# The attention bias row is added to each token tile by GpSimd instead of VectorE

## The edit

The add of the bias row leaves VectorE. GpSimd does it as one 128x1024 float32 add, for tile `p + 1` between the two chains of tile `p`, with the waits that VectorE had.

```diff
@@ block.gpsimd
+            def add_bias(p):
+                g.wait_ge(xt_ld[p % 2], 16 * (p // 2 + 1))
+                if p == 0:
+                    g.wait_ge(bc_ld, 48)
+                    g.wait_ge(yb_ev, 4)
+                if p >= 3:
+                    g.wait_ge(xq_ev, p - 2)
+                    g.wait_ge(x1_st[p % 3], 16 * (p // 3))
+                g.tensor_tensor(out=wtile(p), in0=xtile(p), in1=bfcBC[:], op=ALU.add
+                                ).then_inc(xb_ev, 1)
+
+            add_bias(0)
             for p in range(NTK):
                 layer_stats(p, 0, h1_ev, sq1_ev, st1_ev)
+                if p + 1 < NTK:
+                    add_bias(p + 1)
                 layer_stats(p, 10, h2_ev, sq2_ev, st2_ev)
@@ block.vector, attn_residual(p)
                 v.wait_ge(xt_ld[p % 2], 16 * (p // 2 + 1))
-                if p >= 3:
-                    v.wait_ge(xq_ev, p - 2)
-                    v.wait_ge(x1_st[p % 3], 16 * (p // 3))
-                v.tensor_tensor(out=wtile(p), in0=xtile(p), in1=bfcBC[:], op=ALU.add
-                                ).then_inc(xb_ev, 1)
                 v.wait_ge(xb_ev, p + 1)
```

## What the kernel has to compute

```python
qkv = jnp.einsum('bsd,ed->bse', x, w_qkv)            # D = 1024, S = 2048, 16 sequences
q, k, v = jnp.split(qkv, 3, axis=-1)
att = jax.nn.softmax(jnp.einsum('bqd,bkd->bqk', q, k) * scaling, axis=-1)
y = jnp.einsum('bqk,bvd->bqd', att, v)               # v enters through its sum over all tokens
y = jnp.einsum('bqd,ed->bqe', y, w_fc) + b_fc        # b_fc: the bias row of the change
h = x + y
attn = layernorm(h) * gamma + beta
x = layernorm(x + attn)                              # x1, kept for the second residual
# then a feed-forward part with ternary weights and 8-bit activations:
# x1 -> quantize -> w1 -> depthwise conv over tokens -> silu -> quantize -> w2
x = layernorm(x + ffn(x))
```

## The kernel as it stood

| what | before |
|---|---|
| median of three runs | 1605.52 us |
| the profiled execution: its own time, its span | 1605.15 us, 1603.6 us |
| busy: PE, VectorE (DVE), ScalarE (ACT), GpSimd (POOL) | 87%, 80%, 68%, 16% |
| mean granted TensorE clock, median of the cores of each die | 0.960, 0.958 |
| TensorE busy from 290 to 590 us (six stretches of 50 us) | 42.5, 40.7, 42.1, 39.5, 33.3, 36.8 us |
| VectorE busy in the same stretches | 46.7, 42.8, 43.7, 42.9, 44.5, 40.5 us |
| ScalarE busy in the same stretches | 40.3, 40.2, 42.1, 42.8, 40.0, 38.4 us |
| GpSimd busy in the same stretches | 13.8, 15.2, 17.4, 19.9, 15.2, 14.3 us |

### Its profile

The page is one execution under the profiler, slowest core; times in us unless marked ns, Lnnn a source line. Parts: engine busy times, 40 slices in busy tenths (PEclk is TensorE's granted clock), DMA queues, the critical chain, the costliest instruction groups (busy, mean ns, idle before and its releaser), DMA issues.

```text
span 1603.6 us, 23316 instructions; the slowest of 8 cores (1599.6 to 1603.6 us)
## 1 busy us (share of the span) xinstructions
PE 1396.0 (87%) x6830; PEld 668.4 (42%) x6830; DVE 1282.5 (80%) x1638; ACT 1085.1 (68%) x1540; POOL 258.8 (16%) x577
## 2 busy tenths in 40 slices
PE   1897988888877765669999999989999999999987
PEld 0342343333333344434444444446744444444443
DVE  0342499988888889888998988978988988988951
ACT  0442278878888877757867867766867867877752
POOL 3000032223342332100100100100201100110021
PEclk9998899999999887889999999999999999999999
DMA  9986478755667644120111111110111120100111
GB/s 149 217 227 209 157 246 267 249 184 188 211 220 256 227 153 134 58 86 1 53 34 54 54 40 47 53 58 28 54 47 40 54 59 27 53 27 27 53 54 66
DMA packets 65838, 177.36 MB, mean 111 GB/s; under 512 B 4752, under 2 KB 29488, under 8 KB 61616
## 3 DMA queue, kind: packets, MB, share of 16 engines
q1 hardware_dynamic: 39984, 138.11, 26.5%
q0 software_dynamic: 4480, 12.58, 5.0%
q10 hardware_dynamic: 21248, 25.17, 4.4%
HBM read 146.47 MB, written 41.96 MB: 118 GB/s over the span
## 4 chain that ended last, share of the span: by engine, by line
PE 55%; DVE 19%; issue 11%; ACT 6%; DMA 4%; DVEq 3%; POOLq 1%; POOL 0%; ACTq 0%; SPq 0%
PE psy L622 23%; PE psc L597 22%; PE psc L710 2%; DVE hb L969 2%; DVE wt L919 2%; PE psy L721 2%; PE psy L696 2%; DVE xt L921 2%; PE psy L751 2%; DVE qc L930 2%; DVE hb L962 2%; DVEq L931 2%; DMA wks<-wk 2%; DVE wt L908 2%; DVE mxc L841 1%
## 5 line engine op out<-in xcount | busy, mean ns | idle before, releaser
L597 PE MATMUL psc<-xqF,tw 128*128 128x512 bf16 (+1 forms) x2560 | 485.9, 345 | 46.0 <-DVE ub L957 45.5
L622 PE MATMUL psy<-tw,hq 128*128 128x512 fp8e4 x2048 | 469.8, 382 | 0.8 <-ACT hq L1390 0.8
L597 PEld LDWEIGHTS psc<-xqF,tw 128*128 128x128 fp8e4 x2560 | 253.9, 100 | 266.4 <-issue 60.3
L622 PEld LDWEIGHTS psy<-tw,hq 128*128 128x128 f16 x2048 | 201.5, 98 | 240.0 <-issue 8.6
L710 PE MATMUL psc<-xT,GT 128*128 128x512 bf16 x1024 | 243.4, 394 | 57.2 <-ACT junk L1251 56.4
L1341 ACT ACTIVATE hb<-ub,cbcol,cws 128x512 f32<-128x512 f32 x256 | 197.2, 806 | 8.7 <-ACT ub L1319 0.7
L957 DVE TENSOR_TENSOR ub<-psc,f1bc 128x1024 f32<-128x1024 f32 (+1 forms) x160 | 161.5, 1009 | 49.8 <-PE psc L597 44.8
L1354 ACT ACTIVATE hb<-hb 128x1024 f32<-128x1024 f32 x120 | 126.6, 1055 | 102.1 <-DVE hb L969 101.4
L969 DVE SCALAR_TENSOR_TENSOR hb<-ub,cws,hb 128x512 f32<-128x512 f32 x256 | 182.8, 746 | 3.3
L962 DVE SCALAR_TENSOR_TENSOR hb<-ub,cws,hb 128x512 f32<-128x512 f32 x256 | 182.3, 744 | 0.0
L710 PEld LDWEIGHTS psc<-xT,GT 128*128 128x128 bf16 x1024 | 100.3, 101 | 189.3 <-issue 88.1
(11 more groups left out here) (122 smaller groups left out, 1339.3 us busy)
## 6 DMA issues: line engine op xcount, KB each, us to landing
sta<-w1T SPq DMA_DIRECT2D x24, 1024.0 KB, 7.3
sta<-w2T SPq DMA_DIRECT2D x24, 1024.0 KB, 8.4
xt<-x_tm SPq DMA_DIRECT2D x32, 512.0 KB, 6.8
x1s<-wt ACTq DMA_DIRECT2D x32, 512.0 KB, 3.1
rb<-x1s SPq DMA_DIRECT2D x32, 512.0 KB, 3.4
y<-rb SPq DMA_DIRECT2D x32, 512.0 KB, 2.8
xT<-x_fm POOLq DMA_DIRECT2D x16, 512.0 KB, 54.1
stb<-w1T SPq DMA_DIRECT2D x8, 1024.0 KB, 9.9
```

Of the source, the lines that this page charges most:

```text
L597: mm = t.matmul(psp[n % 2][:, a * 512:a * 512 + w], tw1[:, dc * H + c * 128:dc * H + c * 128 + 128], xqF[:, base:base + w], start=(dc == 0 ...
L622: return t.matmul(bank[:], hq[:, c * TT + sq * 128:c * TT + sq * 128 + 128], tw2[:, c * D + h * DH:c * D + (h + 1) * DH], start=False, sto ...
```

## Forecast, written ahead of the run

VectorE was taken to bound the stage: 2.3 us of blocking less 1.0 us gain is 1.3 us a tile, 40 us over 31 tiles, giving 1645 us, or 1640 us after some absorption; range 1578 to 1658 us.

## Timing with the edit

New time over old: 1.0106, so slower.

The changed kernel takes 1623.64 us (three runs, 1621.93 to 1623.99) against 1605.52 us. The ratio is 1.0106, with a 95% interval of 1.0092 to 1.012: some 17 us slower. The two medians named lie 18.1 us apart; against 1606.46 us, the median of the runs of the kernel before that went with the experiments, it is 17.2 us. Some runs show a lower granted clock on one die and take longer (with no add one took 1687.11 us, at 0.883 to 0.887 on four cores, against the median of 1578.71 us), and the ratios leave them out.

What follows compares the result with a forecast made beforehand.

Steps and rivals of the forecast that it cites:

- the size of the stall: In VectorE's critical chain: blocked for GpSimd's whole add, an estimated 2.3 us a tile over 31 tiles.
- VectorE bounds this stage: Stage of the change, 290 to 580 us: VectorE hardly waits, its largest idle time 11.8 us over 20 tiles.
- the removal gives 1.0 us a tile: On VectorE: of each removed add of 1.22 us, 1.0 us a tile counts as gain.
- the discount: Before the first affine operation: ScalarE still busy, so part of the 1.22 us saving returns as longer wait.
- the add takes 2.3 us on GpSimd: GpSimd's wide add: estimated 2.3 us by the 1.9 ratio of narrow operations, 0.29 against 0.15 us.
- the two engines exclude each other: GpSimd and VectorE: no overlap on such operations; a 0.29 us GpSimd operation took 1.17 us beside a wide VectorE one.
- every one of 31 tiles pays the whole of it: Over 31 tiles: each pays the 2.3 us block, less 1.0 us gain, net 1.3 us a tile, 40 us.
- other waits absorb some 5 us: In a few slots that wait for weight loads: some of the loss is absorbed, 1645 us becoming 1640 us.
- the add gets in between the first affine operation and the second: At VectorE's affine operations: waiting GpSimd gets in after the first, blocking VectorE for the add's 2.3 us.
- the other side: GpSimd's add runs after or beside the affine operations, then under reductions; only 31 x 1.0 us gain remains: 1574 us.

## Looking back

### Why the prediction was wrong

The forecast was 1640 us; the kernel took 1623.64 us against 1605.52 us. The main cause of the outcome is the one that was forecast: VectorE's operations with two inputs from SBUF stand still while GpSimd reads for its add, and that costs more than the saved add gives. With the add left out on both engines the kernel took 1578.71 us, so the add on GpSimd costs 45 us and its removal from VectorE gives 27.5 us; the difference is the measured loss of some 17 us. With a write of the same tile in the add's place, which reads nothing, the kernel took 1579.05 us, so the waits and the signal are not what costs. The step that failed is the size of the stall: the forecast put it at 71 us, less 5 us that other waits absorb, so 66 us, and 45 us were measured.

- That VectorE bounds this stage: right. Its operations carried the time in both directions, 27.5 us for 39.0 us of adds removed and 45 us for 52 us of stretch.
- That the removal gives 1.0 us a tile, 31 us, since ScalarE is not free earlier: nearly right in size, by luck for the most part. It gave 27.5 us, 0.86 us a tile. The forecast expected the discount as a longer wait before the first affine operation (layer norm's shift and multiplication by gamma), and that wait grew by only 2.6 us, from 11.8 to 14.4 us. More came back elsewhere: with no add VectorE waited 12.2 us for weight pieces, where it waited 3.9 us in the kernel before, and 12.2 us before the row maxima, where it waited 6.5 us.
- That the add takes 2.3 us on GpSimd, from the ratio of narrow operations: right, it takes 2.35 us. The Trainium skill, page "GPSIMD Engine Reference", section "3.1 Elementwise — side-by-side cycle accounting", has a ratio of 1.96 for an add of 2048 columns; here it is 2.35 to 1.22, 1.93.
- That the two engines exclude each other, read from a GpSimd operation of 0.29 us that took 1.17 us beside the weight rounding: right for the add, but that row is of another kind than the forecast took it for. The rounding reads one tile from SBUF, not two. It also collided with a GpSimd write (2.09 us instead of 1.29), and the same write left the two-input affine operations at 1.28 us. So the row did not show what an operation with two inputs would do.
- That every one of 31 tiles pays the whole of it, 71 us: this step failed. The first two affine operations were stretched by 46.7 + 4.1 us, and one convolution by 1.35 us: 52 us in all. A blocked operation mostly paid 2.09 us and not 2.3: it was released 0.08 us after the add began, and ended 1.10 us behind it, less than its own 1.28 us. And only 26 of the 32 adds met a wide operation that they could block. Of the last four, where VectorE's list has units of the feed-forward part, only one did. Two of them fell mainly into VectorE's idle time and one passed under a reduction. These lines of the changed kernel show one that fell into idle time (L555 is GpSimd's add, L939 a row reduction):

```profile
580.49 2.35 POOL L555 TENSOR_TENSOR wt<-xt,bfcBC 128x1024 f32<-128x1024 f32 x1
...
581.90 1.22 DVE L939 TENSOR_REDUCE qc<-wt 128x1 f32<-128x1024 f32 x1 [2.65 <-ACT wt L1287]
```

- That other waits absorb some 5 us: nearly right, 52 us of stretch cost 45 us of time. The stretched stage spent 3.5 us on weight loads where the shorter one with no add spent 12.2 us, and 8.5 us against 12.2 us before the row maxima; its wait before the first affine operation was longer, 18.8 against 14.4 us.
- That the add gets in between the first affine operation and the second: it mostly began ahead of the first, by 0.08 us. The order was as forecast only in the two tiles where the add had to wait for its tile (L928 is the first affine operation, L930 the second):

```profile
492.99 1.28 DVE L928 SCALAR_TENSOR_TENSOR wt<-wt,lnc,gammaBC 128x1024 f32<-128x1024 f32 x1
...
493.22 3.27 POOL L555 TENSOR_TENSOR wt<-xt,bfcBC 128x1024 f32<-128x1024 f32 x1 [1.35 <-DMA xt<-x_tm]
...
494.19 3.38 DVE L930 TENSOR_TENSOR xt<-xt,betaBC 128x1024 f32<-128x1024 f32 x1
```

  In this timeline of the changed kernel GpSimd waits for L928 to end (3.27 us instead of 2.35) and goes ahead of L930, which pays 2.17 us. The price is nearly the same either way.
- That the add might fall under reductions and be free (the other side, 1574 us): it did not in the change. When it was held until the second residual was done, the stall at the affine operations vanished, but the kernel took 1594.78 us, since later statistics cost some 10 us and convolutions in the last slots were stretched by 7.9 us.

The sum for VectorE nearly closes, from 180 to 700 us: 52.2 us of stretch, less 39.0 us of adds, less 32 x 0.1 us of hand-over between the add and the residual, plus 7.0 us more idle before the first affine operation and 2.0 us more before the row maxima, is +19.0 us; the spans differ by 1622.1 - 1603.6 = 18.5 us. Terms of under 1.5 us each are left out, and so are the units of the feed-forward part, fewer of which fall before 700 us in the changed kernel.

### What to carry to other kernels

Before work goes from VectorE to GpSimd, look at what VectorE runs at the moment when GpSimd comes free: here a GpSimd add of 2.35 us cost VectorE 2.09 us if an operation with two SBUF inputs was due, and nothing under reductions. Of the two places tried, the one at the instant of the signal that also releases VectorE's two-input operation was the worse, by 29 us. Count the price tile by tile from the timeline, since only the tiles where the two meet pay it, and count separately what the longer GpSimd list delays.

### What the runs showed of the hardware

- A stalled operation is recorded as busy: 3.37 us for one that takes 1.28 us. The group's mean of 2742 ns mixes stretched and free ones, and no idle time shows the stall.
- A GpSimd write of 128x1024 float32 took 0.985 us on average and disturbed no two-input operation of VectorE (the first affine operation stayed at 1.28 us); the add of the same size took 2.35 us and did. Beside the weight rounding, which has one SBUF input, the write was not harmless: one rounding took 2.09 us instead of 1.29.
- The narrow operations of GpSimd are held up by VectorE in turn. In the changed kernel one of 0.29 us took 1.16 us beside the weight rounding (first two lines; L869 is the rounding, L539 an operation of the statistics), and the same line took 0.29 us where VectorE had a row maximum (L855):

```profile
416.76 1.27 DVE L869 TENSOR_SCALAR sta<-sta,wqcols 128x2048 f32<-128x2048 f32 x1
...
417.02 1.16 POOL L539 TENSOR_SCALAR lnc<-lnc 128x1 f32<-128x1 f32 x1 [0.68 <-ACT junk L1281]
...
427.53 0.29 POOL L539 TENSOR_SCALAR lnc<-lnc 128x1 f32<-128x1 f32 x1 [0.68 <-ACT junk L1281]
427.63 1.22 DVE L855 TENSOR_REDUCE mxc<-psc 128x1 f32<-128x1024 f32 x1
```

- TensorE's waits grew with the stall: before its score matmuls from 57.2 to 71.6 us over the span, while the mean granted clock of die 0 went from 0.960 to 0.952 and these matmuls from 394 to 409 ns. With no add the slowest core had 0.960 again. No run separates what the clock alone costs here, but TensorE does not bound this stage: from 180 to 700 us VectorE waited 8.1 us for its scores in the changed kernel, less than the 12.1 us with no add.
